# One table column of seven batch chunks fetched row by row by SyncE instead of gathered by GpSimd

## The chip, the core and the metric

The kernel runs on one core of a Trainium2 chip. The core has five engines that work side by side and tell each other through semaphores: TensorE (PE, with its weight loads as PEld), VectorE (DVE), ScalarE (ACT), GpSimd (POOL) and SyncE (SP). The metric is device time in microseconds; the median of three runs of the kernel before is 576.35.

## What is computed

27 embedding tables are looked up for 2048 samples; all pairwise dot products of a sample's 27 rows, the rows themselves and 16 dense values go through a small network.

```python
e = jnp.stack([tbl_0[ids[:, 0]], ..., tbl_26[ids[:, 26]]], axis=1)        # 2048 x 27 x 128
interactions = jnp.einsum('bfd,bgd->bfg', e, e)[:, triu_i, triu_j]       # 351 pairs
h = jnp.concatenate([e.reshape(B, -1), interactions, dense_ctx], axis=1)  # 2048 x 3823
h = jnp.maximum(h @ W_top1 + b_top1, 0.0)                                 # 512
h = jnp.maximum(h @ W_top2 + b_top2, 0.0)                                 # 256
y = h @ W_top3
```

## The kernel before

The batch is cut into 16 chunks of 128 samples. Chunk c is written as c = 2m + par, so that the loops run over m and have an even and an odd chunk in their body. For every chunk POOL issues 27 indirect DMAs (line 222), one for each table: each gathers 128 rows of 512 bytes into one of nine slots of `rows`. The ids of a chunk stand in `idx[par]`. A slot may be filled again when the feature nine gathers earlier has been turned, so each gather waits for the semaphore `x_turned`.

PE takes features in groups of four (the seventh group has three: 24, 25, 26). It turns each gathered tile (line 241) into a PSUM bank; ACT's `high` and DVE's `low` split the turned values into two parts, a high and a low one, and write them to `x_split`. PE multiplies these with the resident first-layer weights, three matmuls for each feature (lines 256 to 258), while it turns the next group. Into the same stretch it weaves work of the chunk before: the dot products (line 269), the turning of the packed pairs and dense values (line 279), their matmuls (lines 288 to 292), and, for the chunk before that one, the turning of the first layer's output h1 (line 299) and the second layer (lines 309 to 314). The order is written out by hand: in step `g` of a chunk the group g + 1 is turned, so the last group of a chunk is turned at `g == 5`, right before `turn_pairs`, and the first group of the next chunk at `g == 6`. The last chunk has an order of its own (`last_chunk`): its sixth group (features 20 to 23) is turned before the pair matmuls of chunk 14, its seventh (24 to 26) after them and after `turn_h1`.

SP loads the ids, the identity and the weights at the start; the weights pass through a staging area and are split by ACT and DVE for the first 47 us. Afterwards SP runs a loop: when a chunk has been turned it loads ids two chunks ahead (line 165), and when a chunk's pairs have been turned it loads the next chunk's dense values with four DMAs (line 169). ACT has no DMAs. All five engines take their instructions in order.

Of the kernel before, what the change touches and what calls it, by code (L numbers as in the profile page):

```python
# [28 lines left out]
P = 128  # L29
NF = 27  # L30
BATCH, DENSE, H1, H2 = 2048, 16, 512, 256
# [8 lines left out]
GROUP = 4  # L40
# [5 lines left out]
DW = NF + SHIFTS  # L46
AHEAD = 6
LAST_GROUPS = {1: 1, 3: 2, 6: 3}
STAGE = 4
# [6 lines left out]
def mlp_tower(nc, t, out):  # L56
# [4 lines left out]
    with ExitStack() as ctx:  # L61
# [31 lines left out]
        w3 = sb("w3", [P, H2])  # L93
        ident = sb("ident", [P, P])
        idx = [sb(f"idx{i}", [P, NF], t["ids"].dtype) for i in range(2)]
        y = sb("y", [P, NC])
# [14 lines left out]
        whole_act, whole_dve = sem("whole_act"), sem("whole_dve")  # L111
        ident_in, consts_in, cleared = sem("ident_in"), sem("consts_in"), sem("cleared")
        dense_in, slots_freed = sem("dense_in"), sem("slots_freed")
        x_turned, x_high, x_low = sem("x_turned"), sem("x_high"), sem("x_low")
# [48 lines left out]
        def _(sp):  # L163
            def load_ids(m, par, c):
                sp.dma_start(idx[par][:, :], ids[c]).then_inc(idx_in[par], 16)

            def load_dense(c):
                for j in range(Q):
                    sp.dma_start(packed[FP * j:FP * j + FP, NPAIR:NPAIR + DENSE],
                                 dense[c, j]).then_inc(dense_in, 16)  # L170

            load_ids(0, 0, 0)
            sp.dma_start(ident[:, :], t["ident"]).then_inc(ident_in, 16)
            load_ids(0, 1, 1)
            w2_tiles = t["W_top2"].rearrange("(t k p) n -> t p k n", p=P, k=H1 // H2)
# [24 lines left out]

            with sp.Fori(0, NC // 2 - 1) as m:
                for par in range(2):
                    chunk(m, par)
            for par in range(2):
                chunk(NC // 2 - 1, par, last=True)
            sp.wait_ge(y_copied, 1)
# [3 lines left out]
        @block.gpsimd  # L210
        def _(pool):
            def gathers(m, par, first=False):
# [13 lines left out]

            for par in range(2):
                gathers(0, par, first=True)
            with pool.Fori(1, NC // 2) as m:
                for par in range(2):  # L230
                    gathers(m, par)

        @block.tensor
        def _(pe):
            def turn(m, par, f):

                slot, use = slot_of(par, f)
                pe.wait_ge(gathered[slot], (m * USES + use + 1) * 16)
                if f % GROUP == 0 and not (isinstance(m, int) and m == 0 and par == 0 and f == 0):
                    pe.wait_ge(x_low, (m * 2 + par) * NG + f // GROUP)  # L240
                nc.tensor.transpose(xt[:, f % GROUP, :], rows[:, slot, :], ident[:, :]).then_inc(x_turned, 1)  # L241

            def turn_group(m, par, g):
                for f in features(g):
                    turn(m, par, f)

# [73 lines left out]

            def chunk(m, par, first=False, last=False):

                c = 2 * m + par
                pm, pp = before(m, par)
                for g in range(NG):
# [7 lines left out]
                    if g >= QUADS // 2:  # L333
                        turn_group(*ahead)
                    fc1(m, par, fs[:part], first)
                    if g == 6:
                        fc1_pairs(pm, pp, c - 1)
                    if g < QUADS // 2:
                        turn_group(*ahead)
                    if g < QUADS // 2:  # L340
# [20 lines left out]
            def last_chunk():  # L361
# [4 lines left out]
                for q in range(QUADS):  # L366
                    grams(m, 0, q)
                    fc1(m, 1, [q])
                    if q in LAST_GROUPS:
                        turn_group(m, 1, LAST_GROUPS[q])  # L370
                    if q == 2:
                        fc2(c - 2)
                fc1(m, 1, [8, 9])
                turn_group(m, 1, 4)
                fc1(m, 1, [10, 11, 12])
                turn_pairs(m, 0, c - 1)
                fc1(m, 1, [13])
                turn_group(m, 1, 5)
                fc1_pairs(m, 0, c - 1)
                fc1(m, 1, [14])  # L380
                turn_h1(c - 1)
                turn_group(m, 1, 6)
                fc1(m, 1, [15, 16])
# [15 lines left out]
            chunk(0, 1, first=True)  # L399
            with pe.Fori(1, NC // 2 - 1) as m:  # L400
                for par in range(2):
                    chunk(m, par)
            chunk(NC // 2 - 1, 0)
            last_chunk()
# [3 lines left out]
        @block.scalar  # L408
        def _(act):
            def high(m, par, g):  # L410
                n = len(features(g))
# [42 lines left out]

            def chunk(m, par, first=False):
                c = 2 * m + par
                for g in range(NG):
# [9 lines left out]
                    if g == 5:  # L467
                        pairs_high(c - 1)
                    if g == 6:
                        relu1(1 - par, c - 1)  # L470

            def first_chunk():
                for g in range(NG + 1):
                    for k in weights_before(g):
                        w_split(k)
                    high(*((0, 0, g) if g < NG else (0, 1, 0)))

            def last_chunk():
# [7 lines left out]
                high(m, 1, 4)  # L486
                pairs_high(c - 1)
                high(m, 1, 5)
                relu1(0, c - 1)
# [14 lines left out]
            chunk(NC // 2 - 1, 0)  # L504
            last_chunk()

        @block.vector
        def _(dve):
# [118 lines left out]
            first_chunk()  # L627
            chunk(0, 1, first=True)
            with dve.Fori(1, NC // 2 - 1) as m:
                for par in range(2):  # L630
                    chunk(m, par)
# [37 lines left out]
```

## Time and profile before

| | |
|---|---|
| median of the runs | 576.35 us (576.3 to 577.05) |
| the profiled execution | 576.45 us, of which its span is 574.6 us |
| PE busy | 523.2 us, 91% |
| POOL busy | 412.5 us, 72%, 432 gathers of 0.954 us in the mean |
| DVE, ACT busy | 304.1 us (53%), 251.9 us (44%) |
| granted TensorE clock | 0.996 of full speed in the mean |

The rows below come from the page of the profiled execution and from its trace. Times are microseconds from the span's start unless they are marked ns. A row of a timeline gives start, duration, engine, line and operation with output and inputs; what stands in brackets is the time that the engine sat idle before it and what ended that. "issue" means that the profile shows nothing the engine waited for. SPq is SP's queue of instructions that issue DMAs. A DMA's landing time runs from its issue until its data are there.

### The profile page before, as it was taken

What the parts mean: (1) busy time and instruction counts of PE and PEld (TensorE: products, weight loads), DVE (VectorE), ACT (ScalarE), POOL (GpSimd) and SP (SyncE); (2) the same over time, 40 slices, a digit from 0 to 9 for tenths busy, and PEclk for the clock granted to TensorE, in tenths of its full rate; (3) what the DMA queues carried; (4) which work ended last, traced back from release to release, by engine and by line L of the source; (5) the groups of instructions that cost most, each with busy time, mean ns of one, the idle gap of its engine ahead of it and who ended that gap; (6) DMA issues with size and microseconds to landing.
All of it is one profiled execution on the core that took longest, in us unless ns stands there. A gap on an engine that the chain in (4) does not pass through costs nothing.

```text
span 574.6 us, 9683 instructions
## 1 busy us (share of the span) xinstructions
PE 523.2 (91%) x2689; PEld 483.5 (84%) x2689; DVE 304.1 (53%) x799; ACT 251.9 (44%) x745; POOL 412.5 (72%) x436
## 2 busy tenths in 40 slices
PE   1888899899998989999898999999899998999896
PEld 1668799798897979889897988989798897988794
DVE  5885536355463645535364563636446364555664
ACT  6885335253443424334253443425344342434462
POOL 6777777777777777777777777777777777777700
PEclk9999899999999999999999999999999999999999
DMA  7882222221212122121211222121121222212100
GB/s 215 262 256 74 52 57 52 57 52 51 56 50 56 51 53 55 50 56 50 54 53 51 56 50 56 50 55 52 50 56 51 52 55 52 56 50 55 49 11 1
DMA packets 24530, 37.60 MB, mean 65 GB/s; under 512 B 12864, under 2 KB 13776, under 8 KB 24512
## 3 DMA queue, kind: packets, MB, share of 16 engines
q0 software_dynamic: 13824, 28.34, 18.9%
q1 hardware_dynamic: 10688, 9.05, 5.3%
q8 instruction: 8, 0.13, 0.1%
q14 instruction: 10, 0.08, 0.0%
HBM read 37.35 MB, written 0.01 MB: 65 GB/s over the span
## 4 chain that ended last, share of the span: by engine, by line
PE 66%; DMA 17%; issue 8%; POOL 4%; ACT 2%; DVE 1%; POOLq 0%; SPq 0%; DVEq 0%
PE acc L256 15%; DMA rows<-in_tbl_dram,idx 13%; PE acc L257 12%; PE acc L258 12%; PE gram L269 9%; PE x_turned_bank L241 7%; POOL rows L222 4%; DMA arena<-in_w_dram 4%; PE acc L288 2%; PE acc L292 2%; PE acc L289 2%; PE misc L299 1%; PE misc L314 1%; PE misc L310 1%; PE misc L309 1%
## 5 line engine op out<-in xcount | busy, mean ns | idle before, releaser
L222 POOL DMA_INDIRECT rows<-in_tbl_dram,idx x432 | 412.3, 954 | 133.7 <-issue 107.3
L256 PE MATMUL acc<-w_high,x_split 128*128 128x512 f32 x432 | 197.7, 458 | 0.8 <-DVE x_split L513 0.8
L257 PE MATMUL acc<-w_low,x_split 128*128 128x512 f32 x432 | 173.2, 401 | 0.0
L258 PE MATMUL acc<-w_high,x_split 128*128 128x512 f32 x432 | 172.6, 399 | 0.0
L435 ACT ACTIVATE arena<-gram 32x108 f32<-32x108 f32 x512 | 128.6, 251 | 73.3 <-PE gram L269 64.1
L535 DVE TENSOR_TENSOR arena<-gram,arena 32x108 f32<-32x108 f32 x512 | 135.6, 265 | 30.8 <-ACT arena L435 25.1
L513 DVE TENSOR_TENSOR x_split<-x_turned_bank,x_split 128x512 fp32r<-128x512 f32 (+1 forms) x112 | 75.2, 671 | 114.3 <-ACT x_split L414 114.2
L257 PEld LDWEIGHTS acc<-w_low,x_split 128*128 128x128 f32 x432 | 134.7, 312 | 0.2
L256 PEld LDWEIGHTS acc<-w_high,x_split 128*128 128x128 f32 x432 | 132.7, 307 | 2.0 <-DVE x_split L513 1.2
L258 PEld LDWEIGHTS acc<-w_high,x_split 128*128 128x128 f32 x432 | 132.0, 306 | 0.5
L241 PE MATMUL x_turned_bank<-ident,rows 128*128 128x128 f32 x432 | 82.1, 285 | 43.7 <-DMA rows<-in_tbl_dram,idx 39.2
L241 PEld LDWEIGHTS x_turned_bank<-ident,rows 128*128 128x128 f32 x432 | 55.6, 141 | 68.5 <-DMA rows<-in_tbl_dram,idx 47.6
L414 ACT CAST x_split<-x_turned_bank 128x512 fp32r<-128x512 f32 (+1 forms) x112 | 63.9, 570 | 108.9 <-PE x_turned_bank L241 108.9
L269 PE MATMUL gram<-x_split 128*128 128x256 f32 x512 | 87.7, 294 | 1.5 <-DVE w_low L527 1.4
L269 PEld LDWEIGHTS gram<-x_split 128*128 128x128 f32 x512 | 72.5, 190 | 4.7 <-issue 1.6
L563 DVE TENSOR_TENSOR turned_low<-misc,turned_high 128x512 fp32r<-128x512 f32 x16 | 11.1, 692 | 64.0 <-ACT turned_high L453 64.0
L556 DVE TENSOR_TENSOR turned_low<-misc,turned_high 128x384 fp32r<-128x384 f32 x16 | 8.9, 557 | 39.6 <-ACT turned_high L444 39.6
L527 DVE TENSOR_TENSOR w_low<-gram,w_high 128x512 fp32r<-128x512 f32 (+1 forms) x32 | 21.9, 691 | 12.3 <-ACT w_high L423 11.8
L444 ACT CAST turned_high<-misc 128x384 fp32r<-128x384 f32 x16 | 7.7, 479 | 41.7 <-PE misc L279 41.7
L449 ACT ACTIVATE arena<-acc 128x512 f32<-128x512 f32 x16 | 9.6, 597 | 36.9 <-PE acc L292 36.9
L544 DVE STREAM_TRANSPOSE arena<-arena 128x864 f32<-128x864 f32 (+1 forms) x32 | 25.0, 819 | 0.1
L439 ACT COPY arena<-arena 128x351 f32<-128x351 f32 x16 | 8.2, 513 | 27.8 <-DVE arena L544 27.8
(42 smaller groups left out, 267.9 us busy)
## 6 DMA issues: line engine op xcount, KB each, us to landing
arena<-in_w_dram SPq DMA_DIRECT2D x27, 256.0 KB, 3.5
rows<-in_tbl_dram,idx POOLq DMA_INDIRECT x432, 2.5
packed<-in_dense_ctx_dram SPq DMA_DIRECT2D x64, 2.0 KB
arena<-in_w_tail_dram SPq DMA_DIRECT2D x2, 256.0 KB, 3.5
arena<-in_W_top_dram SPq DMA_DIRECT2D x2, 256.0 KB, 5.1
idx<-in_ids_dram SPq DMA_DIRECT2D x16, 13.5 KB
arena<-in_w_tail_dram SPq DMA_DIRECT2D x1, 224.0 KB, 3.4
b<-in_b_top_dram SPq DMA_DIRECT2D x1, 128.0 KB
```

The lines of the kernel that those rows point to most:

```text
L222: nc.gpsimd.indirect_dma_start(rows[:, slot, :], None, t[f"tbl_{f}"], bass.IndirectOffsetOnAxis(ap=idx[par][:, f:f + 1], axis=0),).then_in ...
L241: nc.tensor.transpose(xt[:, f % GROUP, :], rows[:, slot, :], ident[:, :]).then_inc(x_turned, 1)
L256: nc.tensor.matmul(acc[par][:, :], xh, w1h[:, f, :], start=f == 0, stop=False)
L257: nc.tensor.matmul(acc[par][:, :], xh, w1l[:, f, :], start=False, stop=False)
L258: nc.tensor.matmul(acc[par][:, :], xl, w1h[:, f, :], start=False, stop=False)
L269: mm = nc.tensor.matmul(gram[q % 2][:, i, :, :], xs[par][:, 0, s:s + Q, :], xs[par][:, :, s:s + Q, :], start=True, stop=True)
L414: nc.scalar.copy(xs[par][:, 0, :, a:a + n], xt[:, 0:n, :].rearrange("p f s -> p s f")).then_inc(x_high, 1)
L435: nc.scalar.mul(d, gram[q % 2][a:a + FP, :, 0, a:a + NF].rearrange("p t g -> p g t"), 0.5).then_inc(gram_half, 1)
L513: nc.vector.tensor_tensor(xs[par][:, 1, :, a:a + n], xt[:, 0:n, :].rearrange("p f s -> p s f"), xs[par][:, 0, :, a:a + n].bitcast(F32), AL ...
L527: nc.vector.tensor_tensor(low_part, whole, high.bitcast(F32), ALU.subtract).then_inc(w_low, 1)
L535: ins = nc.vector.tensor_tensor(d, gram[q % 2][a:a + FP, :, 1, a:a + NF].rearrange("p t g -> p g t"), d, ALU.add)
L544: nc.vector.transpose(d_samp[:, a:a + n, 0:FP], d_feat[:, 0:n, :]).then_inc(d_turned, 1)
```

## The change

SP fetches feature 26 of the odd chunks 3, 5, ... 15 itself. The ids of that column are loaded once into `fetch_ids`, one partition for each of the seven chunks. For each chunk SP loads 16 ids at a time into registers and issues one DMA for each row, 128 in all, into one of two buffers of `fetched_rows`; then it waits until all rows have landed and raises `fetched_done`. A buffer is filled again when all features of the chunk that used it have been turned. POOL leaves these seven gathers out but keeps its count of slots. PE turns the fetched tile in place of the gathered one; because a buffer's number is written into the instruction, its loop now has four chunks in its body (two values of m, one for each buffer) and three passes instead of six. The loads of ids and dense values move from SP to ACT, right behind the cast of the turned pairs.

```diff
         def _(sp):
+            def fetch(n):
+                if n >= FETCH_BUFFERS:
+                    earlier = 2 * (n - FETCH_BUFFERS + FETCH_FROM) + 1
+                    sp.wait_ge(x_turned, (earlier + 1) * NF)
+                for r in range(0, P, IDS_AT_ONCE):
+                    _, rows_of = nc.values_load_multi_w_load_instructions(
+                        fetch_ids[n:n + 1, r:r + IDS_AT_ONCE], engines=[mybir.EngineType.SP],
...
+                    for i, row in enumerate(rows_of):
+                        sp.dma_start(fetched[r + i:r + i + 1, n % FETCH_BUFFERS, :],
+                                     t[f"tbl_{FETCHED}"][bass.ds(row, 1), :]).then_inc(fetched_rows[n], 16)
+                sp.wait_ge(fetched_rows[n], 16 * P)
+                sp.sem_inc(fetched_done, 1)
...
-            sp.wait_ge(cleared, 1)
-            load_dense(0)
-            def chunk(m, par, last=False):
-                c = 2 * m + par
-                if not last:
-                    sp.wait_ge(x_turned, (c + 1) * NF)
-                    load_ids(m, par, c + 2)
-                if not (last and par == 1):
-                    sp.wait_ge(pair_turned, c + 1)
-                    load_dense(c + 1)
...
+            sp.dma_start(fetch_ids[:, :], odd[FETCH_FROM:, 1, :, FETCHED],
+                         allow_slow_non_contiguous=True).then_inc(fetch_ids_in, 16)
+            sp.wait_ge(fetch_ids_in, 16)
+            for n in range(FETCHES):
+                fetch(n)
...
         def _(pool):
+                    if f in but:
+                        continue
...
+                gathers(m, 0)
+                gathers(m, 1, but=(FETCHED,))
...
         def _(pe):
+                if buffer is not None and par == 1 and f == FETCHED:
+                    pe.wait_ge(fetched_done, m - FETCH_FROM + 1)
+                    source = fetched[:, buffer, :]
...
-            with pe.Fori(1, NC // 2 - 1) as m:
-                for par in range(2):
-                    chunk(m, par)
+            with pe.Fori(0, (FETCHES - 1) // FETCH_BUFFERS) as k:
+                for buffer in range(FETCH_BUFFERS):
+                    for par in range(2):
+                        chunk(k * FETCH_BUFFERS + (FETCH_FROM + buffer), par, buffer=buffer)
...
         def _(act):
                     if g == 5:
                         pairs_high(c - 1)
+                        load_dense(c)
+                        if not last:
+                            load_ids(par, c + 2)
...
             def first_chunk():
+                act.wait_ge(cleared, 1)
+                load_dense(0)
```

In the built programs SP's instructions behind the last weights read as follows. Before (the ISA rows are register instructions, `w` is the third layer's weights):

```order
L188 DMA w<-in_W_top_dram 128x256
L169 DMA packed<-in_dense_ctx_dram 32x16 [waits cleared]
L169 DMA packed<-in_dense_ctx_dram 32x16 x3
L201 UNCONDITIONAL_BRANCH
L201 ISA
L165 ISA [waits x_turned]
L165 DMA idx<-in_ids_dram 128x27
L169 ISA [waits pair_turned]
L169 DMA packed<-in_dense_ctx_dram 32x16
```

And after the change, up to the first fetched row; the last two rows come 128 times in a fetch, and the load of registers once for 16 of them:

```order
L206 DMA w<-in_W_top_dram 128x256
L208 DMA fetch_ids<-in_ids_dram 7x128x1
L180 TENSOR_LOAD fetch_ids [waits fetch_ids_in]
L185 ISA
L185 DMA fetched_rows<-in_tbl_dram 1x128
```

SP's loop over chunks is gone: 896 single-row DMAs in 56 blocks of 16 stand in its place.

ACT's instructions at the end of chunk 1 (`turned_high` is the cast of the turned pairs, `x_split` that of the next chunk's first group, `arena<-acc` the relu of the first layer), before:

```order
L439 COPY arena<-arena 128x27x13 [waits d_turned]
L414 CAST x_split<-x_turned_bank 128x128x3 [waits x_turned]
L444 CAST turned_high<-misc 128x384 [waits pair_turned]
L414 CAST x_split<-x_turned_bank 128x128x4 [waits x_turned]
L449 ACTIVATE arena<-acc 128x512 [waits acc_done]
```

and after:

```order
L465 COPY arena<-arena 128x27x13 [waits d_turned]
L440 CAST x_split<-x_turned_bank 128x128x3 [waits x_turned]
L470 CAST turned_high<-misc 128x384 [waits pair_turned]
L433 DMA packed<-in_dense_ctx_dram 32x16 x4
L429 DMA idx<-in_ids_dram 128x27 [waits x_turned]
L440 CAST x_split<-x_turned_bank 128x128x4 [waits x_turned]
L475 ACTIVATE arena<-acc 128x512 [waits acc_done]
```

Five DMAs now stand between the cast of the pairs and the two instructions behind it.

PE's instructions in the last chunk around its last group, after the change (before, the row with `fetched_rows` reads as its neighbours, from `rows` and with a wait for `gathered8`):

```order
L315 MATMUL misc<-ident,arena 128x128 [waits h1_done]
L315 MATMUL misc<-ident,arena 128x128 x3
L257 MATMUL x_turned_bank<-ident,rows 128x128 [waits x_low,gathered6]
L257 MATMUL x_turned_bank<-ident,rows 128x128 [waits gathered7]
L257 MATMUL x_turned_bank<-ident,fetched_rows 128x128 [waits fetched_done]
L272 MATMUL acc<-w_high,x_split 128x512
```

The place of the turning is the same; only its source and the semaphore are others.

## Rows read from the trace of the kernel before

**Rows 1.** Page, section 1: busy time, share of the span, instructions of each engine.

```profile
PE 523.2 (91%) x2689; PEld 483.5 (84%) x2689; DVE 304.1 (53%) x799; ACT 251.9 (44%) x745; POOL 412.5 (72%) x436
```

**Rows 2.** Waits: engine, line, what ended them, us in total, times, longest.

```profile
POOL rows L222 <- issue: 107.3, 352, 0.3
...
PEld x_turned_bank L241 <- DMA rows<-in_tbl_dram,idx: 47.6, 66, 2.4
...
POOL rows L222 <- PE x_turned_bank L241: 24.1, 79, 0.3
```

**Rows 3.** Timeline of POOL, 249 to 277 us: three of its gathers.

```profile
249.09 0.94 POOL L222 DMA_INDIRECT rows<-in_tbl_dram,idx  x1 [0.30 <-issue]
...
274.07 0.94 POOL L222 DMA_INDIRECT rows<-in_tbl_dram,idx  x1 [0.30 <-issue]
275.32 1.22 POOL L222 DMA_INDIRECT rows<-in_tbl_dram,idx  x1 [0.30 <-PE x_turned_bank L241]
```

**Rows 4.** All gathers by their line: ns least, median, most; first and last start.

```profile
L222 POOL DMA_INDIRECT rows<-in_tbl_dram,idx x432: 940/944/1640, 2.8 to 545.5; - x144
...
DMA to landing us min/median/max: 2.4/2.5/5.0
```

**Rows 5.** Timeline of PE, end of chunk 7 and start of chunk 8.

```profile
271.62 0.33 PE L241 MATMUL x_turned_bank<-ident,rows 128*128 128x128 f32 x1 [0.41 <-DMA rows<-in_tbl_dram,idx]
...
275.42 0.33 PE L241 MATMUL x_turned_bank<-ident,rows 128*128 128x128 f32 x1 [0.33 <-DMA rows<-in_tbl_dram,idx]
...
280.68 0.33 PE L241 MATMUL x_turned_bank<-ident,rows 128*128 128x128 f32 x1 [1.02 <-DMA rows<-in_tbl_dram,idx]
...
286.12 0.50 PE L256 MATMUL acc<-w_high,x_split 128*128 128x512 f32 x1
```

**Rows 6.** Timeline of PE in chunk 15: features 23 and 24 to 26.

```profile
544.42 0.33 PE L241 MATMUL x_turned_bank<-ident,rows 128*128 128x128 f32 x1 [0.95 <-DMA rows<-in_tbl_dram,idx]
...
548.06 0.49 PE L241 MATMUL x_turned_bank<-ident,rows 128*128 128x128 f32 x3
```

**Rows 7.** Line 169, the dense loads on SP: ns least, median, most.

```profile
L169 SPq DMA_DIRECT2D packed<-in_dense_ctx_dram x64: 315/316/428, 42.6 to 542.9; - x64
L169 SPq FUSED_REGOPS  x56: 37/37/42, 76.5 to 518.4; - x56
L169 SPq MOVE packed<-in_dense_ctx_dram x56: 29/29/38, 76.9 to 518.5; - x56
```

**Rows 8.** Timeline of SP: the four dense loads of one chunk, merged.

```profile
177.01 1.81 SPq L169 DMA_DIRECT2D packed<-in_dense_ctx_dram  x4
```

**Rows 9.** Line 165, the loads of ids on SP.

```profile
L165 SPq DMA_DIRECT2D idx<-in_ids_dram x16: 346/351/424, 0.8 to 485.2; - x16
```

**Rows 10.** DMA issues: count, KB each, median us from issue to landing.

```profile
arena<-in_W_top_dram SPq DMA_DIRECT2D x2, 256.0 KB, 5.1
...
ident<-in_ident_dram SPq DMA_DIRECT2D x1, 64.0 KB, 2.1
out_dram<-arena SPq DMA_DIRECT2D x1, 8.0 KB, 1.4
```

**Rows 11.** A short access of on-chip memory: the clearing of one column.

```profile
L625 DVE MEMSET packed<- x1: 59/59/59, 3.5 to 3.5; 128x1 f32 x1
```

**Rows 12.** Timeline of SP: its last load ahead of the dense values.

```profile
42.15 0.43 SPq L188 DMA_DIRECT2D w<-in_W_top_dram  x1
```

**Rows 13.** Timeline of PE: feature 26 of chunk 3.

```profile
139.30 0.33 PE L241 MATMUL x_turned_bank<-ident,rows 128*128 128x128 f32 x1 [0.29 <-DMA rows<-in_tbl_dram,idx]
```

**Rows 14.** Timeline of ACT from the cast of the turned pairs to relu.

```profile
279.05 0.48 ACT L444 CAST turned_high<-misc 128x384 fp32r<-128x384 f32 x1 [2.79 <-PE misc L279]
281.04 0.59 ACT L414 CAST x_split<-x_turned_bank 128x512 fp32r<-128x512 f32 x1 [1.51 <-PE x_turned_bank L241]
283.98 0.60 ACT L449 ACTIVATE arena<-acc 128x512 f32<-128x512 f32 x1 [2.35 <-PE acc L292]
```

**Rows 15.** Line 400, the branch of PE's loop: ns least, median, most.

```profile
L400 PEldq COMPARE_BRANCH x6: 76/225/239, 144.9 to 485.0; - x6
```

More of the change, by code:

```diff
@@ L47 @@
 AHEAD = 6
+FETCHED = NF - 1
+FETCH_FROM = 1
+FETCH_BUFFERS = 2
+FETCHES = NC // 2 - FETCH_FROM
+IDS_AT_ONCE = 16
+LAST_BUFFER = (FETCHES - 1) % FETCH_BUFFERS
 LAST_GROUPS = {1: 1, 3: 2, 6: 3}
@@ L94, in mlp_tower @@
         ident = sb("ident", [P, P])
+        fetched = sb("fetched_rows", [P, FETCH_BUFFERS, P])
+        fetch_ids = sb("fetch_ids", [FETCHES, P], t["ids"].dtype)
         idx = [sb(f"idx{i}", [P, NF], t["ids"].dtype) for i in range(2)]
@@ L112, in mlp_tower @@
         ident_in, consts_in, cleared = sem("ident_in"), sem("consts_in"), sem("cleared")
+        fetch_ids_in, fetched_done = sem("fetch_ids_in"), sem("fetched_done")
+        fetched_rows = [sem(f"fetched_rows{n}") for n in range(FETCHES)]
         dense_in, slots_freed = sem("dense_in"), sem("slots_freed")
@@ L163, in _ @@
         def _(sp):
[L164 to L172, printed above, removed]
+            def fetch(n):
[5 more added lines that the diff above has]
+                        fetch_ids[n:n + 1, r:r + IDS_AT_ONCE], engines=[mybir.EngineType.SP],
+                        min_val=0, max_val=t[f"tbl_{FETCHED}"].shape[0] - 1,
+                        skip_runtime_bounds_check_because="ids are row numbers of their tables")
+                    for i, row in enumerate(rows_of):
[3 more added lines that the diff above has]
+                sp.sem_inc(fetched_done, 1)
+            sp.dma_start(idx[0][:, :], ids[0]).then_inc(idx_in[0], 16)
             sp.dma_start(ident[:, :], t["ident"]).then_inc(ident_in, 16)
-            load_ids(0, 1, 1)
+            sp.dma_start(idx[1][:, :], ids[1]).then_inc(idx_in[1], 16)
             w2_tiles = t["W_top2"].rearrange("(t k p) n -> t p k n", p=P, k=H1 // H2)
@@ L211, in _, with gathers @@
         def _(pool):
-            def gathers(m, par, first=False):
+            def gathers(m, par, first=False, but=()):
                 pool.wait_ge(idx_in[par], 16 * (m + 1))
@@ L228, in _, with turn, turn_group @@
                 gathers(0, par, first=True)
-            with pool.Fori(1, NC // 2) as m:
-                for par in range(2):
-                    gathers(m, par)
+            with pool.Fori(FETCH_FROM, NC // 2) as m:
+                gathers(m, 0)
+                gathers(m, 1, but=(FETCHED,))
         @block.tensor
         def _(pe):
-            def turn(m, par, f):
+            def turn(m, par, f, buffer=None):
                 slot, use = slot_of(par, f)
-                pe.wait_ge(gathered[slot], (m * USES + use + 1) * 16)
+                source = rows[:, slot, :]
+                if buffer is not None and par == 1 and f == FETCHED:
+                    pe.wait_ge(fetched_done, m - FETCH_FROM + 1)
+                    source = fetched[:, buffer, :]
+                elif buffer is not None and slot == slot_of(1, FETCHED)[0]:
+                    pe.wait_ge(gathered[slot], (m * (USES - 1) + FETCH_FROM + use + 1) * 16)
+                else:
+                    pe.wait_ge(gathered[slot], (m * USES + use + 1) * 16)
                 if f % GROUP == 0 and not (isinstance(m, int) and m == 0 and par == 0 and f == 0):
                     pe.wait_ge(x_low, (m * 2 + par) * NG + f // GROUP)
-                nc.tensor.transpose(xt[:, f % GROUP, :], rows[:, slot, :], ident[:, :]).then_inc(x_turned, 1)
-            def turn_group(m, par, g):
+                nc.tensor.transpose(xt[:, f % GROUP, :], source, ident[:, :]).then_inc(x_turned, 1)
+            def turn_group(m, par, g, buffer=None):
                 for f in features(g):
-                    turn(m, par, f)
+                    turn(m, par, f, buffer)
             def fc1(m, par, fs, first=False):
@@ L319, in before, with chunk @@
                 return (m, 0) if par else (m - 1, 1)
-            def chunk(m, par, first=False, last=False):
+            def chunk(m, par, first=False, buffer=None):
                 c = 2 * m + par
@@ L333, in chunk @@
                     if g >= QUADS // 2:
-                        turn_group(*ahead)
+                        turn_group(*ahead, buffer)
                     fc1(m, par, fs[:part], first)
@@ L338, in chunk @@
                     if g < QUADS // 2:
-                        turn_group(*ahead)
+                        turn_group(*ahead, buffer)
                     if g < QUADS // 2:
@@ L399, in _ @@
             chunk(0, 1, first=True)
-            with pe.Fori(1, NC // 2 - 1) as m:
-                for par in range(2):
-                    chunk(m, par)
-            chunk(NC // 2 - 1, 0)
+            with pe.Fori(0, (FETCHES - 1) // FETCH_BUFFERS) as k:
+                for buffer in range(FETCH_BUFFERS):
+                    for par in range(2):
+                        chunk(k * FETCH_BUFFERS + (FETCH_FROM + buffer), par, buffer=buffer)
+            chunk(NC // 2 - 1, 0, buffer=LAST_BUFFER)
             last_chunk()
@@ L409, in _, with load_ids, load_dense @@
         def _(act):
+            def load_ids(par, c):
+                act.wait_ge(x_turned, (c - 1) * NF)
+                act.dma_start(idx[par][:, :], ids[c]).then_inc(idx_in[par], 16)
+            def load_dense(c):
+                for j in range(Q):
+                    act.dma_start(packed[FP * j:FP * j + FP, NPAIR:NPAIR + DENSE],
+                                  dense[c, j]).then_inc(dense_in, 16)
             def high(m, par, g):
@@ L453, in h1_copy, with chunk @@
                 nc.scalar.copy(th[:, :, :], misc_turn).then_inc(h1t_high, 1)
-            def chunk(m, par, first=False):
+            def chunk(m, par, first=False, last=False):
                 c = 2 * m + par
@@ L503, in _ @@
                     chunk(m, par)
-            chunk(NC // 2 - 1, 0)
+            chunk(NC // 2 - 1, 0, last=True)
             last_chunk()
```

15 lines of the change are left out of this document (8 added, 7 removed).

## The prediction

> **What bounds the kernel now.** I read the engine totals first. TensorE (PE) is busy for 91% of the span and GpSimd (POOL) for 72% [rows 1], so PE looks like the bound. The list of waits corrects that. PE waits for gathered table rows 66 times, 47.6 us in all, while POOL's waits for PE's slots are 0.3 us at most, no longer than its idle time before any other gather [rows 2]. In the timeline POOL issues a gather every 1.249 us without a break: 20 starts lie between 249.09 and 274.07 [rows 3], and the first of a chunk takes 0.3 us more (1.22 instead of 0.94). 27 x 1.249 + 0.3 is 34.0 us for a chunk, and the first and last of the 432 starts, 2.8 and 545.5 [rows 4], span the program but its tail. So POOL's issue sets the pace, and PE catches up with it in each chunk at three places. In chunk 7 these are 271.62 (feature 23), 275.42 (feature 26) and 280.68 (feature 3 of the next chunk), with waits of 0.41, 0.33 and 1.02 us [rows 5], 1.76 in a chunk. In between PE is behind its gathers and works without a wait.
>
> The end differs. In chunk 15 the last gather that PE waits for is that of feature 23, turned at 544.42. The pair matmuls and the turning of h1 follow, and the last three features are turned at 548.06 [rows 6], when their gathers (the last issued at 545.50, some 2.5 us from issue to landing [rows 3, 4]) have just landed. From there PE and its partners run 574.6 - 548.06 = 26.5 us to the end.
>
> **What the change removes.** Seven of the 432 gathers, feature 26 of chunks 3, 5, ... 15. Each takes 1.249 us from POOL's chain. Six of them stand ahead of the decisive gather, feature 23 of chunk 15; the seventh stands behind it, where PE is busy anyway. So the gain is at most 6 x 1.249 = 7.5 us, not 8.7. Can PE follow? Behind a removed gather the stretch from feature 23 to the next chunk's feature 3 gets 1.25 shorter on POOL; PE's waits in the rest of it, 0.33 + 1.02 = 1.35, cover that with 0.1 to spare, and a small delay is made good at the next 0.41. POOL's slots don't hold it back, since its waits for PE are no longer than its ordinary gap.
>
> **What the change adds on SP, which decides.** A fetch is 8 register loads of 16 ids each, 128 times a register instruction, a MOVE and a DMA of one row of 512 bytes, a wait until all have landed, and one increment. Seven fetches stand in one line; what is queued behind that wait is the next fetch, and PE waits for each at feature 26 of its chunk.
>
> One row: SP already issues DMAs of this form, with the address in a register: the dense loads, FUSED_REGOPS 37 ns, MOVE 29 and DMA 316 [rows 7]. Four of them fill 1.81 us from the first start to the last end [rows 8], so one comes every (1.81 - 0.316) / 3 = 0.498 us. They write 32 pieces each; the ids, 128 pieces, take 351 ns [rows 9]. By that slope of 0.36 ns a piece, a DMA of one piece takes 0.305, and a row 0.487: 128 rows are 62.4 us. Bounds: 63.7 by the dense loads as they are, and 128 x 0.182 = 23 if a DMA of one piece cost nothing beyond its register work.
>
> The wait at the end: one landing, 2.1 us for the identity and 1.4 for the result [rows 10]. I take 2.0.
>
> A register load has no row. Below it lies a MOVE of one register, 29 ns; above it a DMA's round trip, 2.1 us. I take one MOVE for each of the 16 registers, 16 x 0.029 = 0.46 us, because the ids lie on the chip, where the shortest access by an engine, a clearing memset, takes 59 ns [rows 11]. Eight loads are then 3.7 us. One fetch is T = 62.4 + 3.7 + 2.0 = 68.1 us.
>
> When is it due? SP is free of the weights at 42.15 + 0.43 = 42.6 [rows 12]; the column of ids must land first, some 3.9 us between the identity's 2.1 and the 5.1 of the W2 tiles [rows 10], so fetch 0 starts near 46.5. Fetch n ends at 46.5 + (n + 1) x T. Chunk 3 turns its feature 26 at 139.30 [rows 13], later fetches are due every 2 x 34.0 - 1.25 = 66.7 us, and the last at 548.06 - 7.5 = 540.6. The last is the tight one: 46.5 + 7T <= 540.6, so T may be 70.6 us. At 68.1 it ends at 523, 17 us early. The second buffer makes this possible, since a fetch starts before the chunk two earlier is over. The limit on a register load, the rest kept, is (70.6 - 64.4) / 8 = 0.78 us.
>
> This is where the Trainium skill speaks, on both sides. Its page "DMA: Bandwidth & Descriptors", in the section on latency and other measured facts, puts the floor of a register load at about 600 ns; by that T is 69.2 and all is in time. Its page "Runtime: NRT & Kernel Launch", under instruction fetch mechanics, gives about 200 ns for each register even in bulk, 3.2 us for sixteen; by that T is 90, and the change loses. No run here shows either.
>
> **What moves to ACT.** Each chunk gets five DMAs behind the cast of the turned pairs. That cast ends at 279.53 in the chunk shown [rows 14]; four times 0.498 and about 0.45 bring ACT to 282.0. Behind them wait the cast of the next chunk's first group, now at 281.04, and relu at 283.98. The first comes 1 us later, but PE needs it only in the next chunk's first matmul at 286.12 [rows 5]; relu keeps 0.7 to spare after PE's 1.25. So nothing, and under 1 us a chunk if an issue costs ACT half as much again. In the weight phase ACT first issues four loads, some 0.4 us beyond its old start; POOL's gathers don't wait for that. PE's loop of four chunks has three passes instead of six, and a backward branch of 225 ns [rows 15] lies within PE's slack: nothing, bounded by 2 us if the longer body has to be loaded again.
>
> **Sum.** The profiled execution took 576.45 us for a span of 574.6; the median of the runs is 576.35. 576.35 - 7.5 = **568.9 us**. Its own range is 567.5 to 571.5 (PE or ACT may keep 2.5 of the gain; the seventh gather may give 1).
>
> **Rivals.**
> 1. SP is late, on the other side: a register load costs a trip to memory. From T = 70.6 on PE stands at the last fetch, and the time is 46.5 + 7T + 26.5 + 1.9 = 74.9 + 7T. At T = 71.6 the gain is gone. With 1.4 us a load T is 75.6 and the time 604; with 2.1 it is 643. For it: 0.78 us is little for an instruction that reads memory, and each microsecond of T counts seven times. Against it: the DMA of a single piece may cost less than 0.305, and each 10 ns of that are worth 9 us at the end.
> 2. The 16 registers of a load are read one after the other. POOL's idle 0.30 between two gathers [rows 3] holds a wait and one increment; at half of that, 0.15 a word, a load is 2.4 us, T 83.6 and the time 660. The rule on this is the runtime page's of the Trainium skill; with its 0.2 the sum would be 706.
> 3. PE or ACT takes over as the bound: with 1.35 us of waits against 1.25 removed, a little more work eats the gain. 1 us lost in each of the pairs leaves 571 to 575.
> 4. The change doesn't do what it says: POOL stays at 34.0 a chunk because something else paces it. Then 576.
>
> **How the numbers follow.** A difference under 0.2% (1.2 us) can't be told from none. In time: 0.50; rival 1: 0.26; rival 2: 0.13; rival 3: 0.08, of which 0.06 are faster and 0.02 same; rival 4: 0.03. Faster 0.56, same 0.05, slower 0.39. The range runs from 566.5 through rival 1 with its bound of 2.1 us (643): 566.5 to 645, which leaves out rival 2 and little else.
>
> **What would show it.** Right: POOL's last gather starts near 537 and its steps stay at 1.249; SP waits for the turning of earlier chunks ahead of the fetches (it is early); PE never waits long for the fetched rows. Wrong: PE's waits for the fetched rows grow with the chunks, SP never waits for PE, and the register loads or the row DMAs stand with more than 0.78 and 0.30 us. Rival 3 would show as PE without waits and slots that POOL waits for. The prediction fails above all on the two prices that no row of before shows, the register load and the DMA of one piece.

## The result and the profile after

The changed kernel takes 569.46 us (568.48 to 570.44) against 576.58 us for the kernel before beside it: a ratio of 0.987, 95% interval 0.986 to 0.9884, so 6.7 to 8.1 us less. The prediction was 568.9, with 567.5 to 571.5 as the forecast's own range; the stated range, 566.5 to 645, would also have held a loss of 68 us. The profiled execution, the slowest of four, took 570.44 us, of which its span is 568.6. I tell first what SP, PE, POOL and ACT show there, since the right time has two wrong prices in it.

**SP.** The groups of the three lines that fetch, and SP's waits (columns as in [rows 2] and [rows 7]):

```profile
L180 SPq TENSOR_LOAD <-fetch_ids x56: 1133/1232/1443, 47.5 to 493.1; - x56
```

```profile
L185 SPq FUSED_REGOPS  x896: 37/37/51, 48.7 to 500.5; - x180
L185 SPq MOVE fetched_rows<-in_tbl_dram x896: 29/29/38, 48.8 to 500.6; - x180
L185 SPq DMA_DIRECT2D fetched_rows<-in_tbl_dram x896: 224/225/318, 48.9 to 500.7; - x180
```

```profile
SPq L214 <- DVE arena L669: 65.0, 1, 65.0
...
SPq L188 <- DMA fetched_rows<-in_tbl_dram: 8.0, 7, 1.4
...
SPq L180 <- DMA fetch_ids<-in_ids_dram: 4.5, 1, 4.5
SPq L180 <- PE x_turned_bank L257: 1.6, 2, 0.8
```

And a stretch of SP's timeline, the last three rows of the last fetch, merged:

```profile
499.85 1.04 SPq L185 DMA_DIRECT2D fetched_rows<-in_tbl_dram  x3
```

A register load of 16 ids takes 1.232 us, the DMA of one row 0.225. Rows follow each other every (1.04 - 0.225) / 2 = 0.408 us. The first row's DMA of a fetch starts at 48.90, 114.15, 179.19, 243.87, 309.01, 373.98 and 438.64, so T, the time from one fetch to the next, is 65.0 us. SP waits twice for PE to give a buffer back, which says that it is early, and 65 us at the end, after its last row at 500.7.

**PE and POOL.** The timeline of PE in the places of [rows 5] and [rows 6], then the group of the gathers (columns as in the page's list of costliest groups: busy us, mean ns, idle us):

```profile
269.99 0.33 PE L257 MATMUL x_turned_bank<-ident,rows 128*128 128x128 f32 x1 [0.68 <-DMA rows<-in_tbl_dram,idx]
...
273.29 0.27 PE L257 MATMUL x_turned_bank<-ident,fetched_rows 128*128 128x128 f32 x1
...
277.83 0.33 PE L257 MATMUL x_turned_bank<-ident,rows 128*128 128x128 f32 x1 [0.66 <-DMA rows<-in_tbl_dram,idx]
```

```profile
538.49 0.33 PE L257 MATMUL x_turned_bank<-ident,rows 128*128 128x128 f32 x1 [0.94 <-DMA rows<-in_tbl_dram,idx]
...
542.33 0.27 PE L257 MATMUL x_turned_bank<-ident,fetched_rows 128*128 128x128 f32 x1
```

```profile
L231 POOL DMA_INDIRECT rows<-in_tbl_dram,idx x425 | 407.4, 959 | 131.5 <-issue 108.6
```

And the waits of [rows 2] and the gathers of [rows 4], after the change:

```profile
PEld x_turned_bank L257 <- DMA rows<-in_tbl_dram,idx: 37.0, 51, 1.5
...
POOL rows L231 <- PE x_turned_bank L257: 20.7, 68, 0.3
...
L231 POOL DMA_INDIRECT rows<-in_tbl_dram,idx x425: 940/944/1531, 2.7 to 538.4; - x142
```

PE turns the fetched tile without a wait; of the three waits at the end of chunk 7 two are left. The decisive gather, feature 23 of chunk 15, is turned at 538.49, 5.93 us earlier than in [rows 6], and from the last three features (542.12) PE still needs 26.5 us to the end. That is 1.6 less than the 7.5 predicted. The group of gathers says where it stayed: 425 gathers at 0.944 us, the median of [rows 4], would be 401.2 us, and they took 407.4, that is 6.2 beyond; the 432 of before took 412.3 [rows 1], 4.5 beyond. So the gathers that remain lost 1.7 us more than before. This loss differs from one execution to the next: it is 5.7 in `after_again` and 4.9 and 6.6 in `e5_ids_8` and `e5b_ids_32` below, whose gathers are the same.

**ACT** at the place of [rows 14]:

```profile
276.89 0.48 ACT L470 CAST turned_high<-misc 128x384 fp32r<-128x384 f32 x1 [2.80 <-PE misc L295]
277.02 1.80 ACTq L433 DMA_DIRECT2D packed<-in_dense_ctx_dram  x4
279.08 0.36 ACTq L429 DMA_DIRECT2D idx<-in_ids_dram  x1
279.57 0.59 ACT L440 CAST x_split<-x_turned_bank 128x512 fp32r<-128x512 f32 x1 [2.21 <-issue]
281.13 0.60 ACT L475 ACTIVATE arena<-acc 128x512 f32<-128x512 f32 x1 [0.97 <-PE acc L308]
```

The five DMAs take 2.4 us, the cast behind them comes later, and relu still waits 0.97 us for PE: the DMAs are hidden, as predicted.

### The profile page after: what moved, and what is told of

It reads as the page before. It is cut to its first block, busy times and chain, and to the rows that moved or that the text cites. A ratio compares the mean times of both kernels' runs of the same rounds, so it can differ in the third digit from the quotient of the medians.

```text
span 568.6 us, 12414 instructions
## 1 busy us (share of the span) xinstructions
PE 519.4 (91%) x2689; PEld 483.3 (85%) x2689; DVE 304.1 (53%) x799; ACT 252.5 (44%) x745; POOL 407.6 (72%) x429
## 4 chain that ended last, share of the span: by engine, by line
PE 64%; DMA 17%; issue 9%; POOL 4%; ACT 3%; DVE 2%; POOLq 1%; ACTq 0%; DVEq 0%; SPq 0%
PE acc L272 14%; DMA rows<-in_tbl_dram,idx 13%; PE acc L273 12%; PE acc L274 12%; PE gram L285 9%; PE x_turned_bank L257 6%; POOL rows L231 4%; DMA arena<-in_w_dram 3%; PE acc L304 2%; PE acc L308 2%; PE acc L305 2%; ACT w_high L449 1%; PE misc L315 1%; PE misc L330 1%; PE misc L326 1%
## 5 line engine op out<-in xcount | busy, mean ns | idle before, releaser
L231 POOL DMA_INDIRECT rows<-in_tbl_dram,idx x425 | 407.4, 959 | 131.5 <-issue 108.6
L546 DVE TENSOR_TENSOR x_split<-x_turned_bank,x_split 128x512 fp32r<-128x512 f32 (+1 forms) x112 | 75.3, 672 | 119.1 <-ACT x_split L440 116.6
L257 PE MATMUL x_turned_bank<-ident,rows 128*128 128x128 f32 x425 | 78.0, 282 | 41.5 <-DMA rows<-in_tbl_dram,idx 32.6
```

What stands on the lines that cost most here:

```text
L231: nc.gpsimd.indirect_dma_start(rows[:, slot, :], None, t[f"tbl_{f}"], bass.IndirectOffsetOnAxis(ap=idx[par][:, f:f + 1], axis=0),).then_in ...
L257: nc.tensor.transpose(xt[:, f % GROUP, :], source, ident[:, :]).then_inc(x_turned, 1)
L546: nc.vector.tensor_tensor(xs[par][:, 1, :, a:a + n], xt[:, 0:n, :].rearrange("p f s -> p s f"), xs[par][:, 0, :, a:a + n].bitcast(F32), AL ...
```

## Experiments

Each is the kernel before or the changed kernel with the edit shown (`...` marks lines left out); ratios, with their 95% interval in brackets, stand against the kernel before on the same chip. `e3_again_4`, `e5_ids_8` and `e5b_ids_32` were run once each, so their times have no interval.

### Is the gain POOL's relief alone?

`after_again` is the changed kernel again, to compare with. `e1_left_out` is the kernel before with the seven gathers gone and no fetch:

```diff
 for f in range(NF):
+    if f in but:
+        continue
...
+if later and par in LEFT_OUT and f == NF - 1:
+    source = ident[:, :]
```

> The changed kernel once more, on the same chip as the three others, to compare them with. Both theories: 569.5 us (568.5 to 570.5), ratio to before 0.986 to 0.989, the sum of what gathers take beyond their 1.249 us steps 6.3 us.

> The kernel before with the same seven gathers left out and nothing in their place: in those chunks PE turns the identity instead of the rows of feature 26, so SP fetches nothing and ACT issues nothing. Theory (the whole gain is POOL's relief, and SP's 903 added DMAs are free because they end 38 us early): the same as the changed kernel, 569.5 us within 1 us, and gathers slow at the same kind of places, 6 us beyond their steps in all. Rival (SP's row DMAs share the DMA engines with the gathers and slow them, which is why 6.0 and not 7.5 us came in the profile): 567.5 to 568.5, and the sum beyond the steps falls back to the 4.5 us of before.

`after_again`: 570.44 us, ratio 0.9889 [0.9872, 0.9905]. `e1_left_out`: 569.84, ratio 0.9884 [0.9867, 0.9901]. The two can't be told apart, so SP's 896 row DMAs cost nothing that the times show, and the gain is POOL's. The gathers lose in `e1_left_out` as well:

```profile
L225 POOL DMA_INDIRECT rows<-in_tbl_dram,idx x425 | 406.8, 957 | 131.4 <-issue 108.2
```

That is 5.6 us beyond 425 x 0.944. The rival, in which SP's transfers slow them, wanted 4.5 and a time of at most 568.5: it falls. The cause must be one that follows from POOL's new timing.

`e7_left_out_14` leaves feature 26 out in both chunks of each pair, from chunk 2 on.

> The kernel before with the gather of feature 26 left out in all of chunks 2 to 15, 14 in all, PE turning the identity in their place; nothing is fetched instead. Theory (POOL still sets the pace; PE's waits of 1.76 us a chunk cover 1.25): 13 x 1.25 = 16.2 us off the decisive gather, 560 to 562 us. Rival (PE takes over as the bound, the third of the prediction's rivals, once both chunks of a pair are relieved): 563 to 569, POOL waits for PE's slots longer than 0.3 us, PE's waits for gathers fall below 20 us.

562.06 us, ratio 0.9743 [0.9727, 0.976], just above the range expected. PE keeps waiting for gathers, POOL never over 0.3 us for PE:

```profile
PEld x_turned_bank L254 <- DMA rows<-in_tbl_dram,idx: 37.6, 49, 2.3
...
POOL rows L225 <- PE x_turned_bank L254: 16.8, 55, 0.3
...
L225 POOL DMA_INDIRECT rows<-in_tbl_dram,idx x418 | 400.9, 959 | 129.4 <-issue 110.3
```

So PE has not become the bound even with twice the relief; 15.2 of 16.2 us arrive, and the gathers stand 6.3 us beyond their median.

### What prolongs some gathers?

In the changed kernel's trace the long gathers (over 1 us; the program's first is left aside) stand at feature 1 or 2 of chunks 3 to 15, at feature 22 of the last chunk, and at feature 17 of five, where the kernel before had one. At each of these 19 VectorE was already running an instruction with two operands in SBUF. Five more gathers start during such an instruction, at most 43 ns behind it, and are not prolonged. Another 193 start during a VectorE instruction with at most one operand in SBUF, and none of them takes over 0.953 us. In all 14 traces of this case it is the same: each gather over 1 us but the program's first starts during an instruction with two SBUF operands, and is prolonged by what is left of that less 0.10 to 0.14 us. Feature 17 of chunk 14, POOL's timeline and then DVE's:

```profile
492.43 0.94 POOL L231 DMA_INDIRECT rows<-in_tbl_dram,idx  x1 [0.30 <-issue]
493.68 1.16 POOL L231 DMA_INDIRECT rows<-in_tbl_dram,idx  x1 [0.30 <-issue]
...
493.14 0.42 DVE L602 TENSOR_TENSOR arena<-misc,b 128x256 f32<-128x256 f32 x1
493.60 0.43 DVE L605 SCALAR_TENSOR_TENSOR arena<-arena,w 128x256 f32<-128x256 f32 x1
```

Line 605 starts 80 ns ahead of the gather and reads `arena` and `w`; the gather takes 1.16 us instead of 0.94. `e6_psum_h2` lets the same instruction read one of the two from PSUM (PE then waits a little longer before it uses that bank again; left out below), `e10_both` also cuts the packing add, which is what runs at features 1, 2 and 22, in three:

```diff
-nc.vector.tensor_tensor(h2, bank[:, 0:H2], b2[:, :], ALU.add)
+nc.vector.tensor_tensor(bank[:, 0:H2], bank[:, 0:H2], b2[:, :], ALU.add)
...
-nc.vector.scalar_tensor_tensor(h2, h2, 0.0, w3[:, :], ...)
+nc.vector.scalar_tensor_tensor(h2, bank[:, 0:H2], 0.0, w3[:, :], ...)
```

```diff
+step = -(-SHIFTS // ADDS)
+for k in range(0, SHIFTS, step):
...
-    nc.vector.tensor_tensor(packed[:, 0:NPAIR]...)
+    nc.vector.tensor_tensor(packed[:, k * NF:(k + n) * NF]...)
```

> The changed kernel, with h2 kept in PSUM, so that VectorE's scalar_tensor_tensor of each chunk has one operand in SBUF instead of two. Theory (a gather is prolonged when a VectorE instruction with two SBUF operands is running as it starts; the changed schedule brings this instruction to feature 17 of five chunks, 0.22 to 0.25 us each): those five slow gathers go, and the time falls by 1.0 to 1.3 us against the changed kernel, ratio to it 0.998; the slow gathers at features 1 and 2 stay. Rival 1 (the slow gathers come from DMA traffic or from instruction fetches): all stay, the time is unchanged. Rival 2 (any VectorE instruction does it): they stay at feature 17.

> As the one before, and the add that packs the pairs (0.8 us, two SBUF operands) cut into three instructions of some 0.3 us. Theory: the gather at feature 1 or 2 of each chunk, prolonged by 0.25 to 0.5 us in 13 chunks, is held by at most one piece, 0.15 us or less, so that some 2.5 to 3.5 us more go: 565.5 to 567 us, the fastest of the four. Rival (something else at the chunk's start slows it, such as the first gather's register work): unchanged against the kernel with h2 in PSUM, 568 to 569.5. Rival 2 (the three pieces hold the gather three times): slower than it.

In `e6_psum_h2` the same pair in chunk 14, POOL and then DVE:

```profile
494.30 0.94 POOL L231 DMA_INDIRECT rows<-in_tbl_dram,idx  x1 [0.30 <-issue]
...
494.18 0.43 DVE L605 SCALAR_TENSOR_TENSOR arena<-misc,w 128x256 f32<-128x256 f32 x1
```

DVE is 120 ns ahead, and the gather takes 0.94. No gather at feature 17 is prolonged in this trace; the group's busy time is 406.1 us. The time, 569.36 us with a ratio of 0.987 [0.9855, 0.9886], can't be told from `after_again`; here the trace decides and not the time. `e10_both` takes 567.02, at the upper end of what was expected, ratio 0.9832 [0.9819, 0.9846], which lies clear of the changed kernel's interval. Its gathers:

```profile
L232 POOL DMA_INDIRECT rows<-in_tbl_dram,idx x425 | 403.7, 950 | 132.2 <-issue 106.7
```

2.5 us beyond the median instead of 5.7 in `after_again`. The pieces still hold a gather, by up to 0.24 us where 0.15 was expected, less than the whole add did. So the 0.3 us a chunk that the prediction took as given are a collision with VectorE, and it can be cut.

The Trainium skill states this as a rule (page "SBUF — State Buffer", section "SBUF: two separate sides"): VectorE and GpSimd share a pair of ports, and whoever starts first holds it for its whole instruction, on VectorE's side also one with two SBUF inputs, if GpSimd's instruction reads SBUF. The traces agree where VectorE is first: with one input in PSUM the wait is gone. Where the gather is first, or up to 44 ns behind, they show less than the rule: VectorE's instruction of line 605 takes at most 0.50 us instead of 0.43, although the gather goes on for 0.94.

### What does ACT's part cost?

ACT's first instruction is now a load of dense values; its function table comes behind it (ACT's timeline of the changed kernel):

```profile
3.63 1.79 ACTq L433 DMA_DIRECT2D packed<-in_dense_ctx_dram  x4
5.46 1.28 ACT L448 ACT_TABLE_LOAD   x1 [5.46 <-issue]
6.75 0.59 ACT L448 COPY gram<-arena 128x512 f32<-128x512 f32 x1
```

In the kernel before:

```profile
0.74 1.28 ACT L422 ACT_TABLE_LOAD   x1 [0.74 <-PEq L645]
5.08 0.59 ACT L422 COPY gram<-arena 128x512 f32<-128x512 f32 x1 [3.05 <-DMA arena<-in_w_dram]
```

In the changed kernel the first `gram` matmul starts at 48.43 instead of 46.96, in `after_again` at 49.69, and there POOL waits for a slot:

```profile
POOL rows L231 <- PE x_turned_bank L257: 22.7, 68, 2.2
```

`e2_act_loads` is the kernel before with ACT's loads alone; `e12_late_dense` moves the first ones behind the weights; `e13_all` is `e10_both` with that edit.

```diff
 def first_chunk():
-    act.wait_ge(cleared, 1)
-    load_dense(0)
     for g in range(NG + 1):
...
+    act.wait_ge(cleared, 1)
+    load_dense(0)
     load_ids(0, 2)
```

> The kernel before with one part of the change alone: ACT issues the ids and the dense loads, all gathers stay on POOL, SP fetches nothing. Theory (ACT's first four loads hold its function table's load and its first weight copy back by 1.7 us, the weight phase ends 1.5 to 2.8 us later, and POOL then waits up to 2 us for a slot in chunk 1): the profile shows the first weight copy at 6.75 us instead of 5.08 and the first gram matmul after 48 us; the time 576.6 to 578.5 us. Rival (the prediction: the loads are hidden, in the chunks and at the start): 576.4 us, no wait of POOL over 0.3 us.

> The changed kernel, with ACT's loads of chunk 0's dense values moved from its first place to behind the weight phase. Theory: the table load is at 0.74 us again, the first weight copy near 5.0, the first gram matmul near 47.0, no wait of POOL for PE over 0.3 us; 0.5 to 2 us faster than the changed kernel's 570.4 on this chip, 568.4 to 569.9. Rival (the late weight phase comes from SP's loads, or has slack everywhere but in the profiled executions): the time unchanged, 570 to 570.5.

> The changed kernel with all three edits: h2 in PSUM, the packing add in three pieces, and ACT's first dense loads behind the weight phase. Theory: the gains add up, 0.5 to 1 us below the 567.0 of the first two, 565.7 to 566.5 us. Rival (PE has become the bound, so that POOL's gains no longer count): 567.0.

`e2_act_loads`: 577.05 us, ratio 1.0008 [0.9997, 1.0019]: nothing that can be told from none. Its first copy is at 6.74 as expected, but its first `gram` at 47.43 and not after 48, and POOL waits no longer than 0.3 us for a slot. `e12_late_dense` has its table and its copy back:

```profile
0.74 1.28 ACT L448 ACT_TABLE_LOAD   x1 [0.74 <-PEq L679]
4.85 0.59 ACT L448 COPY gram<-arena 128x512 f32<-128x512 f32 x1 [2.82 <-DMA arena<-in_w_dram]
```

and its first `gram` at 46.33. Its time, 569.49 us with 0.9871 [0.9855, 0.9886], overlaps that of `after_again`. `e13_all` takes 566.82, ratio 0.9826 [0.9813, 0.984], not told from `e10_both` and above the 565.7 to 566.5 expected; of the kernels that make all gathers or fetches it has the lowest time, 3.6 us below `after_again`, and the intervals of the two are apart. So the late start of ACT's first copy is real in the traces. What follows it scatters: in nine profiles with ACT's loads in first place the first `gram` starts between 46.82 and 49.69, 48.05 in the mean, in the five without between 45.65 and 47.12, 46.55 in the mean. Three of the nine show POOL waiting at that point (2.2, 1.9 and 0.8 us), of the five none. What it costs in the median stays open, within 0 and some 1 us.

### How close was SP?

`e8_again_2` and `e3_again_4` issue 2 and 4 of every 16 row DMAs a second time, into a spare buffer.

```diff
+if i < AGAIN:
+    sp.dma_start(spare[r + i:r + i + 1, n % FETCH_BUFFERS, :],
+                 t[f"tbl_{FETCHED}"][bass.ds(row, 1), :]).then_inc(fetched_rows[n], 16)
-sp.wait_ge(fetched_rows[n], 16 * P)
+sp.wait_ge(fetched_rows[n], 16 * (P + AGAIN * (P // IDS_AT_ONCE)))
```

> The changed kernel, with 2 of every 16 row DMAs issued twice (the second copy goes to a spare buffer): 112 more in all, 16 a fetch, which at 0.408 us each make a fetch 65.0 + 6.5 = 71.6 us. Theory (as predicted, only the last fetch counts, and from about 70.6 us a fetch on PE stands at it): the last fetch ends at 47.5 + 7 x 71.6 + 1 = 549.7, some 7.5 us after PE's group 6 of chunk 15 now begins (542.2); 576 to 578 us, PE waits for fetched rows in the last chunk only or above all. Rival (SP's DMAs take turns with others, so a fetch grows by more or less): the row distance in the trace leaves 0.408, and the time moves seven times as much a fetch.

> The changed kernel, with 4 of every 16 row DMAs issued twice: 32 more a fetch. With two of every 16 twice a fetch took 70.1 us and not 71.6, since a second copy came 0.318 us behind the first (its register is ready), so a fetch is now 65.0 + 32 x 0.318 = 75.2 us. Theory (only the last fetch counts, seven times T): the last fetch ends at 48.0 + 7 x 75.2 + 1.3 = 575.7, 33.4 us after 542.3, and the time is 570 + 33.4 = 603 us, with PE waiting for fetched rows in chunk 15 for about 33 us and, a few us each, in some chunks ahead of it. Rival (the work behind the last chunk's fetch shrinks as it waits, or a late fetch holds the next one back too, so that the delays add up otherwise): under 595 or over 612.

`e8_again_2` missed its expectation: 570.07 us, ratio 0.9879 [0.9862, 0.9896], no loss. A second copy finds its address ready and comes 0.32 us behind the first, so T is 70.1 and not 71.6 (first rows at 50.07 and, six fetches on, 470.41). The last fetch's last row is issued at 537.9 and PE turns the tile at 541.7 without a wait. 70.1 us lies under the predicted limit of 70.6 and costs nothing: that side of the limit holds. `e3_again_4` lies on the other side: T is (501.76 - 49.97) / 6 = 75.3, and the time 605.5 us. PE's waits, and its timeline at the last fetched tile:

```profile
PE x_turned_bank L262 <- SPq L193: 35.7, 5, 10.7
```

```profile
566.55 0.40 PE L277 MATMUL acc<-w_high,x_split 128*128 128x512 f32 x1
566.79 0.40 PE L278 MATMUL acc<-w_low,x_split 128*128 128x512 f32 x1
...
575.23 0.48 PE L262 MATMUL x_turned_bank<-ident,fetched_rows 128*128 128x128 f32 x1 [6.96 <-SPq L193]
575.36 0.78 PE L277 MATMUL acc<-w_high,x_split 128*128 128x512 f32 x1
575.94 0.63 PE L278 MATMUL acc<-w_low,x_split 128*128 128x512 f32 x1
576.36 0.63 PE L279 MATMUL acc<-w_high,x_split 128*128 128x512 f32 x1
576.79 0.63 PE L277 MATMUL acc<-w_high,x_split 128*128 128x512 f32 x1
```

The last tile waits for the seventh fetch, and seven times T carries through, as rival 1 said. Its formula, 74.9 + 7T, gives 602.0; the rest, 3.5, is a start 2 us later than assumed (first load at 48.6) and a tail of 603.5 - 575.2 = 28.3 us instead of 26.5. The tail is longer because PE, after 7 us of idle time, goes on slower: the matmuls stand 0.43 us apart where they stood 0.24 apart before the wait. The granted clock by stretches (us of the stretch, busy time and instructions of PE, PEld, DVE, ACT and POOL, PEclk, DMA share, GB/s):

```profile
540.00:568.00 28.00, 26.68 (x145) 24.15 (x144) 16.74 (x46) 13.59 (x43) 19.39 (x20) 1.00 0.18 52
568.00:572.00 4.00, 0.28 (x3) 0.04 (x1) 0.69 (x1) 0.59 (x1) 0.00 (x0) 0.88 0.01 1
572.00:576.00 4.00, 0.77 (x3) 0.68 (x4) 0.00 (x0) 0.25 (x1) 0.00 (x0) 0.50 0.00 1
576.00:580.00 4.00, 4.00 (x16) 3.52 (x15) 1.08 (x4) 0.99 (x5) 0.00 (x0) 0.50 0.00 0
580.00:582.00 2.00, 2.00 (x14) 2.00 (x14) 1.61 (x6) 1.25 (x5) 0.00 (x0) 0.68 0.00 0
582.00:590.00 8.00, 8.00 (x45) 7.78 (x44) 6.79 (x26) 5.99 (x24) 0.00 (x0) 1.00 0.01 3
```

From 572 to 580 the clock is at the lower level, 0.50 or 1.2 GHz: it falls while PE waits, and is back at 1.00 (2.4 GHz) from 582 on, after PE has worked again from 575.23 on. A late transfer thus costs more than its wait: the tail is 1.8 us longer here.

### What does a register load cost?

```diff
-IDS_AT_ONCE = 16
+IDS_AT_ONCE = 8
```

`e5_ids_8` takes 8 ids a load, `e5b_ids_32` takes 32.

> The changed kernel, with 8 ids to a register load instead of 16: sixteen loads a fetch. Theory (the load has a price of its own, 1.2 us, whatever it holds): T = 65.0 + 8 x 1.2 = 74.6, the last fetch ends at 571.5, 599 us. Rival (the price is paid per register, 77 ns each): a load takes 0.6 us, T stays 65, 569.5 us.

> The changed kernel, with 32 ids to a register load: four loads a fetch. Theory (a price of its own, 1.2 us): T = 60.2, and SP's idle time before the result's store grows from 65 to 99 us. Rival (77 ns a register): a load takes 2.4 us, T 65, SP idle 65. The time is 569.5 us in both, since a fetch that ends earlier still is waited for by nobody.

The loads of `e5_ids_8` and, in the second fence, of `e5b_ids_32`:

```profile
L180 SPq TENSOR_LOAD <-fetch_ids x112: 686/783/943, 48.7 to 520.1; - x112
```

```profile
L180 SPq TENSOR_LOAD <-fetch_ids x28: 2027/2120/2135, 48.3 to 473.8; - x28
```

0.783, 1.232 and 2.120 us for 8, 16 and 32 registers: steps of 0.449 for 8 and 0.888 for 16, so 56 ns a register and 0.33 us a load. Both theories are half right, and both expected values of T (74.6 and 65 with 8 ids) are off: T is (458.14 - 49.64) / 6 = 68.1 with 8 ids and (429.69 - 50.59) / 6 = 63.2 with 32. The times are 569.33 and 571.03 us, as they must be while T stays under 70: SP's reserve is no use to anyone.

The Trainium skill's "Runtime: NRT & Kernel Launch" gives about 200 ns a register (section "Instruction fetch mechanics"). The traces show 56 ns a register for this load, which reads SBUF; no run here loads registers from HBM. The Trainium skill's "DMA: Bandwidth & Descriptors" gives a floor of about 600 ns a load (section "Latency and other measured facts"). The smallest load measured, 8 registers, takes 0.78 us, so no run here reaches that floor, but from 8 registers on the load grows with each.

## Why the prediction was right, point by point

- **POOL sets the pace: right.** Each gather left out moves POOL 1.249 us forward, less what the other gathers lose: the last gather starts at 545.5 in the kernel before, at 537.7 with seven gone (`e1_left_out`) and at 529.8 with fourteen (`e7_left_out_14`). And in the changed kernel PE keeps waiting for gathers (37.0 us, 51 times, where [rows 2] had 47.6 and 66). POOL's last gather starts at 538.4, where the forecast said near 537. So rival 4, in which POOL stays as it was, did not come.
- **A gain of 7.5 us: the size was a little off.** The medians differ by 7.1, in `after_again` by 6.1, and in the profile 5.9 arrive at the decisive gather. The missing term is that the gathers' extra time, 0.3 us a chunk, was taken as fixed. It is a collision with VectorE, whose place moves with POOL (it falls on feature 1 or 2, not on a chunk's first gather); the new timing added 1.7 us of them in the profiled execution.
- **T = 68.1 us: 3.1 too long, and as near as that by luck, since two errors of 8 and 10 us cancel.** The prediction put a load at 0.46 us; it takes 1.232, and what T leaves for each of the eight is (65.0 - 52.2 - 1.1) / 8 = 1.46, because the rows behind a load follow a little later than 0.408 (0.419 in the mean): 8.0 us more a fetch. It put a row at 0.487 us by a slope through 32 and 128 pieces; at one piece the DMA takes 0.225 and not 0.305, so a row takes 0.408: 10.1 us less. The landing took 1.14 instead of 2.0. 52.2 + 11.7 + 1.1 = 65.0.
- **A load of at most 0.78 us: the limit was crossed and nothing happened,** since it held only with the rest kept. With the predicted row and the measured load T would have been 62.4 + 11.7 + 1.1 = 75.2, and `e3_again_4` shows what that costs: 605.5 us. Rival 1 was a step away, and its argument against itself (10 ns of a row are worth 9 us at the end) is what decided. That the change was in time thus rests on a price that no row of before showed, as the prediction itself said, and 0.5 for it was not too little.
- **SP is due at 540.6, in time until T = 70.6: right.** PE takes the last tile at 542.3; 70.1 costs nothing and 75.3 costs 35 us, so the limit lies between the two.
- **Rival 2 (16 registers one after the other, 0.15 us each): wrong in size, right in kind.** The load does grow with its registers, by 56 ns each. (The time that goes with 0.2 us is 74.9 + 7 x 90.0 = 704.9, not 706.)
- **Rival 3 (PE or ACT takes over) and the loops: did not come.** In chunk 7 two waits of 0.68 and 0.66 are left.
- **ACT's loads in the chunks cost nothing: right,** though the reserve of 0.7 us for relu left out the cast of 0.59 that stands ahead of it; in the trace 0.97 remain. **At the start: wrong.** The step that failed is "some 0.4 us beyond its old start; POOL's gathers don't wait for that". It counted the four DMAs and not the table load of 1.28 us that comes behind them; the first weight copy starts 1.67 us later, and in three of nine profiles POOL waits, up to 2.2 us, in chunk 1. What that costs in the median stays open.

## What to carry to other kernels

Where one engine's issue sets the pace, an idle queue can take a share of its work even at 0.4 us a row, as long as its own pace stays under the period at which the work is due; work out that limit first, and every price against it, since a constant shortfall adds up over the fetches. A price read from the nearest rows should carry its error through the multiplication: 0.08 us a row was 10 us a fetch and 70 at the end. Before an instruction is put first on an engine, look at what the engine does there anyway, such as loading a table.

## What the runs showed of the hardware

- A register load of SP from SBUF, between 8 and 32 registers: 0.33 us and 56 ns a register. A DMA of one 512-byte piece takes SP 0.225 us to issue, and a second one to the same address register follows after 0.32 us.
- An indirect DMA on GpSimd waits for a VectorE instruction with two SBUF operands that has already been running (for 46 ns or more in the changed kernel, where the gather takes up to 1.53 us instead of 0.94); with at most one operand in SBUF it doesn't (193 gathers, none over 0.953).
- ACT issues a DMA while its own cast still runs: 277.02 lies inside the cast of 276.89 to 277.37.
- After 7 us without work TensorE resumes at a granted clock of 0.50, matmuls of 512 columns 0.43 us apart instead of 0.24 (`e3_again_4`; its three waits of 8.0 to 10.7 us end at 0.50 as well).
